# Entry of layer 1: first query stack by chunks on two queues, value tiles moved, ramp projections in sixteen pieces

**Profile.** The page is one execution under the profiler, slowest core; times in us unless marked ns, Lnnn a source line. Parts: engine busy times, 40 slices in busy tenths (PEclk is TensorE's granted clock), DMA queues, the critical chain, the costliest instruction groups (busy, mean ns, idle before and its releaser), DMA issues.

```text
span 550.3 us, 9839 instructions; the slowest of 8 cores (544.1 to 550.3 us)
## 1 busy us (share of the span) xinstructions
PE 510.5 (93%) x3480; PEld 335.7 (61%) x3480; DVE 381.1 (69%) x1008; ACT 303.4 (55%) x409; POOL 277.0 (50%) x156
## 2 busy tenths in 40 slices
PE   2699999999999999999989989989999999999995
PEld 1488797887666666764578977555454544445321
DVE  0555234447777877743699854988898998988765
ACT  0422222216666656673133223069999899899990
POOL 0311111106898979993150031429759568585731
PEclk9999999999999999999999999979999999999999
DMA  7941147613645535701866824942240340400001
GB/s 195 292 159 57 59 123 186 177 61 90 140 100 129 136 81 138 199 11 59 252 241 194 255 25 65 203 107 30 32 61 12 51 46 16 47 2 0 2 1 38
DMA packets 27486, 56.03 MB, mean 102 GB/s; under 512 B 4797, under 2 KB 16894, under 8 KB 25518
## 3 DMA queue, kind: packets, MB, share of 16 engines
q1 hardware_dynamic: 20190, 47.88, 36.8%
q10 hardware_dynamic: 7248, 7.53, 4.4%
HBM read 36.50 MB, written 7.02 MB: 79 GB/s over the span
## 4 chain that ended last, share of the span: by engine, by line
PE 37%; DVE 4%; issue 4%; ACT 4%; POOL 2%; DMA 0%; ACTq 0%; POOLq 0%; DVEq 0%
PE l_psO L1820 8%; PE l_psR L1767 8%; PE l_psB L1803 4%; PE l_psB L1798 4%; PE mid_acc L1332 3%; PE mid_psS L1343 3%; ACT l_pt L1619 2%; POOL l_pt L1564 1%; PE mid_psV L1300 1%; DVE tile_b L1651 1%; PE l_psB L1751 1%; PE l_psR L1721 1%; DVE split_w L1216 1%; PE l_psR L1836 1%; ACT l_pt L1604 1%
## 5 line engine op out<-in xcount | busy, mean ns | idle before, releaser
L1651 DVE CUSTOM_DVE_ANT_0 tile_b<-l_psR,maskN 128x400 f32<-128x400 f32 (+1 forms) x256 | 132.7, 570 | 19.7 <-PE l_psR L1767 18.7
L1564 POOL TENSOR_TENSOR l_pt<-l_pt,l_maskT 128x1024 f32<-128x1024 f32 x45 | 106.3, 2397 | 54.0 <-ACT l_pt L1604 54.0
L868 DVE TENSOR_REDUCE l_acc<-l_psR 128x1 f32<-128x424 f32 (+1 forms) x160 | 87.2, 590 | 21.5 <-PE l_psR L976 21.1
L713 POOL TENSOR_TENSOR l_pair_sums<-l_pt 128x1024 f32<-128x1024 f32 x31 | 73.5, 2377 | 22.2 <-ACT l_pt L805 21.8
L805 ACT ACTIVATE l_pt<-l_psB 128x1024 f32<-128x1024 f32 x64 | 65.5, 1026 | 26.4 <-PE l_psB L1001 11.7
L1767 PE MATMUL l_psR<-split_w,qst 64*128 64x400 f32 (+1 forms) x256 | 74.3, 417 | 5.5 <-DVE l_acc L1651 2.5
L1619 ACT ACTIVATE l_pt<-l_pt 128x1024 f32<-128x1024 f32 (+1 forms) x76 | 77.9, 1062 | 1.1 <-DVE l_pt L1677 0.5
L1767 PEld LDWEIGHTS l_psR<-split_w,qst 64*128 64x128 f32 x256 | 37.9, 186 | 58.8 <-DVE l_acc L1651 48.7
L704 POOL TENSOR_TENSOR l_tok<-hT,l_tok 128x1024 fp32r<-128x1024 f32 (+1 forms) x9 | 18.6, 2068 | 91.4 <-ACT l_tok L781 91.4
L1820 PE MATMUL l_psO<-l_pt,V 128*32 128x512 f32 (+1 forms) x416 | 59.0, 604 | 1.1 <-ACT l_pt L1619 1.0
L976 PE MATMUL l_psR<-l_kst,l_qst 128*128 128x424 f32 (+1 forms) x160 | 52.4, 385 | 3.9 <-DVE l_acc L868 2.5
(11 more groups left out here) (159 smaller groups left out, 817.3 us busy)
## 6 DMA issues: line engine op xcount, KB each, us to landing
l_kst<-l_later_keys SPq DMA_DIRECT2D x36, 264.1 KB, 4.3
mid_w<-in_w SPq DMA_DIRECT2D x32, 256.0 KB, 4.0
l_later_keys<-tile_c ACTq DMA_DIRECT2D x21, 256.0 KB, 3.4
split_w<-proj SPq DMA_DIRECT2D x48, 100.1 KB, 3.8
l_kst<-proj SPq DMA_DIRECT2D x12, 264.1 KB, 4.4
l_qst<-proj SPq DMA_DIRECT2D x64, 32.0 KB, 2.0
maskN<-in_maskN SPq DMA_DIRECT2D x2, 800.5 KB, 7.7
hT<-in_ctxT SPq DMA_DIRECT2D x2, 800.0 KB, 17.0
```

Source lines behind the costliest of these rows:

```text
L713: pool.tensor_tensor(pair_sums[:, i, :], pt[:, (full - 1) % NPT0, :], pt[:, full % NPT0, :], ALU.add).then_inc(s_pairs, 1)
L868: dve.tensor_reduce(acc[:, h % 2, qt, c:c + 1], psR[:, ring[at] % NR, 0:w], AX.X, ALU.max).then_inc(s_red, 1)
L1564: pool.tensor_tensor(probabilities(n, r), probabilities(n, r), mask_of(t, r), ALU.add).then_inc(s_padd, 1)
L1651: dve.tensor_tensor_reduce(junk[:, n % 2, 0:hi - lo], bank(at)[:, 0:hi - lo], maskN[:, qt % QT, lo:hi], 1.0, -3e38, ALU.add, ALU.max, acc[ ...
```

**Old kernel.**

| what | us |
|---|---|
| median of 3 runs | 552.53 (549.84 to 573.04) |
| the profiled execution's own time | 552.06 |
| its span, slowest of the cores | 550.3 |
| spans of the 8 cores | 544.1 to 550.3 |
| TensorE busy | 510.5 (93%) |
| VectorE busy | 381.1 (69%) |
| ScalarE busy | 303.4 (55%) |
| GpSimd busy | 277.0 (50%) |
| last row of the MLP's products on TensorE ends | 323.9 |
| first `A` of layer 1 starts | 337.86 |

**Task.**

```python
# layer 1, b = 4, l = 512, s = 1601
q = (hidden_state @ Wq + bq).reshape(b, l, KVH, GROUPS, HD).transpose(0, 2, 3, 1, 4)
k = (encoder_hidden_state @ Wk + bk).reshape(b, s, KVH, HD).transpose(0, 2, 1, 3)
v = (encoder_hidden_state @ Wv + bv).reshape(b, s, KVH, HD).transpose(0, 2, 1, 3)
scores = jnp.einsum('bkgld,bksd->bkgls', q, k) * scale
scores = scores + encoder_attention_mask[:, :, None, :, :]
attn = jax.nn.softmax(scores, axis=-1)
out = jnp.einsum('bkgls,bksd->bkgld', attn, v)
# then @ Wo + bo, the residual and a layer norm
```

**Patch.** The copies of the first query stack are split by query chunk: chunk 0 is copied as soon as it is split, one half of the stack from SyncE's queue and one from ScalarE's (there between ScalarE's work on `Q` 0 and `Q` 1), and chunk 1 by SyncE at the start of the last block; the first `A` of each pair of query tiles waits for its own chunk. Two value tiles of the middle move, one ahead of the transposes and one behind them. The ramp goes from 8 items, one after every third `A`, to 16 items, one after every second, with all query pieces ahead of the value pieces; the bias of the ramp's values, a product on TensorE before, is added by GpSimd. The load of `place` is issued earlier, GpSimd computes the low parts of the masks before it copies `place`, and ScalarE runs a one-column exponential at the start of the last block.

```diff
@@ -459,13 +459,11 @@
...
-    work = [("v", t) for t in range(T1 - RAMP_V, T1)]
-    for i, g in enumerate(RAMP_Q):
-        work[3 * i:3 * i] = [("q", g, 0), ("q", g, 1)]
+    work = [("q", g, ko) for g in RAMP_Q for ko in range(KO)] + [("v", t, half) for t in range(T1 - RAMP_V, T1) for half in range(2)]
     out = []
...
         out.append(item)
-        if item[0] == "A" and sum(x[0] == "A" for x in out) % 3 == 0 and work:
+        if item[0] == "A" and item[4] and work:
             out.append(work.pop(0))
@@ -1116,6 +1114,7 @@
...
                 sp.dma_start(wq1[:, :, :], ios["wq1"]).then_inc(s_wq1, 16)
+                sp.dma_start(placed_rows(keep), ios["place"]).then_inc(s_place_in, 16)
                 early = len(PE_KT) - RAW_LATE
@@ -1128,8 +1127,8 @@
...
         sp.wait_ge(s_zeros, 1)
-        sp.wait_ge(s_split, kq[("Q", 1)])
-        copy_queries(sp, qst, q1, 0, s_stack, (0,))
+        sp.wait_ge(s_split, kq[("Q", 0)])
+        copy_first_queries(sp, qst, q1, 0, 0, s_first)
@@ -1181,6 +1180,10 @@
...
                 mm.then_inc(s_sfree, 1)
+                if i == 0:
+                    act.wait_ge(s_zeros, 1)
+                    act.wait_ge(s_split, m)
+                    copy_first_queries(act, qst, q1, 1, 0, s_first)
@@ -1193,9 +1196,6 @@
...
                                ACT.Copy).then_inc(s_sfree, 1)
-        act.wait_ge(s_zeros, 1)
-        act.wait_ge(s_split, kq[("Q", 1)])
-        copy_queries(act, qst, q1, 0, s_stack, (1,))
@@ -1270,8 +1270,10 @@
...
             dve.tensor_tensor(x1[:, q, :], acc[:, q, :], xo[:, q, :], ALU.add).then_inc(s_x1, 1)
+        for t in range(EARLY_V, EARLY_V + 2):
+            values(t)
         dve.memset(qst[:, :, :].bitcast(F32), 0.0).then_inc(s_zeros, 1)
-        for t in range(EARLY_V, T1 - RAMP_V):
+        for t in range(EARLY_V + 2, T1 - RAMP_V):
             values(t)
@@ -1347,12 +1349,14 @@
...
+        value(EARLY_V)
         for q in range(QT):
...
             mm.then_inc(s_s, 1)
+        value(EARLY_V + 1)
         pe.wait_ge(s_sfree, na[("XT", QT - 1)])
@@ -1373,6 +1377,11 @@
...
     return [early[:, i, :] for i in range(len(PE_KT) - RAW_LATE)] + [late[:, i, :] for i in range(RAW_LATE)]
+
+
+def placed_rows(keep):
+
+    return keep["tile_b"][:, 3, 0:2 * P]
@@ -1386,6 +1395,13 @@
...
                          k1[16 * kv:16 * kv + 16, part, :].bitcast(F32)).then_inc(s_k[kv % KSLOTS], 16)
+
+
+def copy_first_queries(queue, qst, q1, e, j, s_first):
+
+    for row, part in ((0, 0), (16, 0), (48, 1)):
+        queue.dma_start(qst[64 * e + row:64 * e + row + 16, 0, j * L:(j + 1) * L].bitcast(F32),
+                        q1[16 * e:16 * e + 16, j, part, :].bitcast(F32)).then_inc(s_first, 16)
@@ -1421,7 +1437,7 @@
...
     place = sb("place", [P, 2, P], F32R)
-    placed = keep["tile_b"][:, 3, 0:2 * P].rearrange("p (a n) -> p a n", a=2)
+    placed = placed_rows(keep).rearrange("p (a n) -> p a n", a=2)
     kst = key_stacks(keep["split_w"])
@@ -1434,7 +1450,7 @@
...
     mv = keep["tile_b"][:, 2, 404:404 + 2 * QT].rearrange("p (q n) -> p q n", q=QT)
-    rstd, mhalf = sb("rstd", [P, QT]), sb("mhalf", [P, 1])
+    rstd, mhalf, one = sb("rstd", [P, QT]), sb("mhalf", [P, 1]), sb("one", [P, 1])
     psR = ps("psR", [P, NR, 512])
@@ -1471,14 +1488,13 @@
...
     raw = raw_masks(keep)
-    ramp = order(plan, "v", "q")
-    ramp = {x: i + 1 for i, x in enumerate([x for x in ramp if x[0] == "v" or x[2]])}
+    ramp = {x: i + 1 for i, x in enumerate([x for x in plan if x[0] == "v" and x[2] or x[0] == "q" and x[2] == KO - 1])}
     value = keep["tile_b"][:, 3, L:2 * L]
...
-        return max([n for x, n in ramp.items() if x[0] == "v" and x[1] in burst], default=0)
+        return sum(x[0] == "v" and x[1] <= max(burst) for x in ramp)
@@ -1502,10 +1518,11 @@
...
+        for e in range(2):
+            copy_first_queries(sp, qst, q1, e, 1, s_first[1])
         copy_queries(sp, qst, q1, 1, s_stack)
...
         copy_keys(sp, kst, k1, 1, s_k)
-        sp.dma_start(placed, ios["place"]).then_inc(s_place_in, 16)
         if RAW_LATE:
@@ -1538,23 +1555,35 @@
...
         pool.memset(mhalf[:, :], -0.5).then_inc(s_half, 1)
+        pool.memset(one[:, :], 0.0)
         pool.memset(mz[:, :, :, :].bitcast(F32), 0.0).then_inc(s_zero, 1)
+        def low_masks(i):
+            pool.wait_ge(s_mhi, i + 1)
+            pool.tensor_tensor(maskP[i][:, 1, :, :], raw[i].rearrange("p (a n) -> p a n", a=2), maskP[i][:, 0, :, :].bitcast(F32),
+                               ALU.subtract).then_inc(s_mlo, 1)
+
+        for i in range(len(PE_KT) - RAW_LATE):
+            low_masks(i)
         pool.wait_ge(s_place_in, 16)
...
             pool.tensor_scalar(raw[i], raw[i], LOWEST, None, ALU.max).then_inc(s_low, 1)
-        for i in range(len(PE_KT)):
-            pool.wait_ge(s_mhi, i + 1)
-            pool.tensor_tensor(maskP[i][:, 1, :, :], raw[i].rearrange("p (a n) -> p a n", a=2), maskP[i][:, 0, :, :].bitcast(F32),
-                               ALU.subtract).then_inc(s_mlo, 1)
+            low_masks(i)
         for item in plan:
-            if item[0] == "q" and item[2]:
+            if item[0] == "q" and item[2] == KO - 1:
                 g = item[1]
                 pool.wait_ge(s_ramped, ramp[item])
+                pool.wait_ge(s_place, 1)
                 pool.tensor_tensor(q1[:, g, 1, :], value, q1[:, g, 0, :].bitcast(F32), ALU.subtract).then_inc(s_q, 1)
+
+            elif item[0] == "v" and item[2]:
+                t, r = item[1], rows(item[1], N1)
+                pool.wait_ge(s_ramped, ramp[item])
+                pool.tensor_tensor(V1[0:r, t, :, 0:D1], V1[0:r, t, :, 0:D1], bv1[0:r, :].rearrange("p (k d) -> p k d", d=D1),
+                                   ALU.add).then_inc(s_biased, 1)
@@ -1570,12 +1599,14 @@
...
+        act.wait_ge(s_zero, 1)
+        act.activation(one[:, :], one[:, :], ACT.Exp)
         for i in range(len(PE_KT)):
...
-            if item[0] == "q" and item[2]:
+            if item[0] == "q" and item[2] == KO - 1:
                 g, n = item[1], ramp[item]
@@ -1584,7 +1615,7 @@
...
-            elif item[0] == "v":
+            elif item[0] == "v" and item[2]:
                 t, n, r = item[1], ramp[item], rows(item[1], N1)
@@ -1741,28 +1772,33 @@
...
             if k == "v" or k == "q":
-                n = ramp[item if k == "v" else (*item[:2], 1)]
-                if n > 4 and (k == "v" or not item[2]):
+                n = ramp[(*item[:2], 1 if k == "v" else KO - 1)]
+                if n > 4 and item[2] == 0:
                     pe.wait_ge(s_ramped, n - 4)
...
             if k == "v":
-                t, r = item[1], rows(item[1], N1)
-                for ko in range(KO):
-                    pe.matmul(psB[0:r, n % 4, 0:P], keep["hT"][:, ko, t * P:t * P + r], wv1[:, ko, :], start=(ko == 0), stop=False)
-                pe.matmul(psB[0:r, n % 4, 0:P], keep["ident"][:, 0:r], bv1, start=False, stop=True).then_inc(s_ramp, 1)
+                _, t, half = item
+                r = rows(t, N1)
+                for ko in range(2 * half, 2 * half + 2):
+                    mm = pe.matmul(psB[0:r, n % 4, 0:P], keep["hT"][:, ko, t * P:t * P + r], wv1[:, ko, :],
+                                   start=(ko == 0), stop=(ko == KO - 1))
+                if half:
+                    mm.then_inc(s_ramp, 1)
             elif k == "q":
-                _, g, half = item
-                for ko in range(2 * half, 2 * half + 2):
-                    mm = pe.matmul(psB[:, n % 4, 0:L], wq1[:, ko, g * P:(g + 1) * P], x1T[:, ko, :], start=(ko == 0), stop=(ko == KO - 1))
-                if half:
+                _, g, ko = item
+                mm = pe.matmul(psB[:, n % 4, 0:L], wq1[:, ko, g * P:(g + 1) * P], x1T[:, ko, :], start=(ko == 0), stop=(ko == KO - 1))
+                if ko == KO - 1:
                     mm.then_inc(s_ramp, 1)
...
                 s, half = p % SLOTS, slice(64 * e, 64 * e + 64)
+                if p == 0 and qt % 2 == c == e == 0:
+                    pe.wait_ge(s_first[qt // 2], 96)
                 if qt == c == e == 0:
-                    pe.wait_ge(s_stack[s], 128 * (p // SLOTS) + 96)
+                    if p:
+                        pe.wait_ge(s_stack[s], 128 * (p // SLOTS) + (96 if s else 0))
                     pe.wait_ge(s_k[p % KSLOTS], 96 * (p // KSLOTS + 1))
@@ -1810,7 +1846,7 @@
...
                 if n_ramp(burst) and not p:
-                    pe.wait_ge(s_ramped, n_ramp(burst))
+                    pe.wait_ge(s_biased, n_ramp(burst))
                 if t == 0 and p:
```

(5 more changed lines are left out.)

**Effect.** Change in run time: +1.4%.

The kernel became slower: 558.8 us median of 4 runs (558.27 to 559.77) against 552.13 before (549.84 the lowest), a ratio of 1.0136 with a 95% interval of 1.0101 to 1.0171. The ratio is taken over fast executions alone, without the slow one of 573.04 us before, so it is not the quotient of the two medians. One execution of the kernel after shows two kinds of cores.

A forecast was written before the change was run, and what follows sets the result against it. The entry was taken as bound by a chain from query chunks through split, copies, barrier and 32 `A` reduced by VectorE to the maxima; gains of 1.4 + 2 + 1.5, about 5 us, took 552.5 to 547.5, range 543.0 to 551.5.

The forecast's parts named there:

- The first `A` comes 1.4 us earlier: At the entry: with only chunk 0 awaited, the barrier falls near 336.3 and the first `A` at about 336.4, 1.4 us gained.
- The value tiles fill TensorE's gap around the transposes of the MLP's result: Around the transposes ahead of the first `A`: the two moved value tiles fill TensorE's gap of 0.7 us.
- The even pieces save 2 us of VectorE's stalls in the ramp: In the ramp: smaller, even pieces without the bias product cut VectorE's 2.6 us of stall to about 0.6, 2 us gained.
- The slow stretch behind the maxima shrinks, 1.5 us: Behind the maxima, where TensorE ran at 0.50: the ramp now lasts until the maxima, so part goes, 1.5 us gained.
- The sum, 5 us faster: Whole kernel: 1.4 + 2 + 1.5, about 5 us, nearly all reaching the end, 552.5 to 547.5 us.
- The strongest way to the other side: In the ramp: late second query chunk and second head's keys idle TensorE, clock falls to 0.50, 556.5 us.

**Why the prediction was wrong.**

Three terms are used below. `A` are layer 1's products of queries and keys whose row maxima VectorE takes; the ramp is the stretch in which the rest of the query and value projections stands between the first head's `A`; and the transposes of the maxima come when this head's 32 `A` are done.

The main cause, shown by runs: the change lengthens TensorE's pause ahead of layer 1's first `A` from 0.8 or 0.9 us to 1.5 to 1.8 us, after which TensorE's granted clock falls from 1.00 to 0.50 on several of the eight cores, and the thinned ramp does not let it come back before the first head's maxima are through. On six of eight cores of the profiled execution the stretch from the first `A` to the maxima's transposes took 29.4 to 30.5 us in place of 21.0; on the two others it took 19.3. With six products put into the pause and nothing else altered, the kernel took 548.34 us in place of 558.80; with the old ramp put back and the pause left, 551.72.

The step of the prediction that failed: its sum took TensorE at full clock from the first `A` to the maxima, and it put the pause that the moved value tiles open ahead of the first `A` at nothing. The low clock cost 10.1 to 11.2 us in this stretch on the six cores (29.4 to 30.5 less 19.3), more than the 5 us that the whole change was to gain.

Point by point:

- *The first `A` comes 1.4 us earlier.* It came 0.8 to 1.1 us earlier than on the cores whose clock before had held (12.2 to 12.3 us behind the MLP before, 11.1 to 11.4 after). The mechanism is right, the size a little off. With the two value tiles put back it came no earlier on seven of eight cores (12.2), and with the tiles moved but the old copies neither (12.2 to 12.3), so the gain needs both, and it comes with the pause. That the first `A` of the profiled core stands at 336.44 us, where 336.4 was forecast, is chance: this core's last MLP product began 1.15 us later than that of the core profiled before, and that core had lost 1.7 us to a low clock in the query products.
- *The value tiles fill TensorE's gap around the transposes of the MLP's result.* True, but they are missing at the end: there they had covered the time in which the second query chunk is split and the barrier is reached. ScalarE began that chunk at 334.39 us, after three DMA issues, and GpSimd ended it at 335.95, while TensorE was done at 334.64. The prediction worked out these times and did not set TensorE's own end beside them.
- *The even pieces save 2 us of VectorE's stalls in the ramp.* They saved 1.7 at full clock (21.0 to 19.3 us). This held. With the same pieces placed two at a time after every third `A`, it was 20.5 to 20.6 us where the clock did not fall behind the pause, so most of the gain comes from the even spread.
- *The slow stretch behind the maxima shrinks, 1.5 us.* It did not: from the transposes to the end it was 190.9 to 191.0 us on the cores where the clock held, against 191.1 to 191.4 on seven of eight before, and the clock still fell behind the maxima on both (0.57 in the first 6.4 us on core 2).
- *The sum, 5 us faster.* On a core whose clock holds the terms add up to about 3 us. The kernel with the six products in the pause, at 548.34 us with the clock held, is 3.6 us below the 551.93 of the kernel before beside it, which would lie in the forecast range; the change as it was forecast does not.
- *The strongest way to the other side.* It named a fall of the clock within the ramp, with 556.5 us, but had late copies of the second chunk and the second head's keys as its trigger, and priced the slower products at a third of TensorE's 15.05 us, beside a wait of 4 us. The trigger was the pause ahead of the ramp, and the price was 29.7 - 19.3 = 10.4 us on the profiled core, since nearly the whole ramp ran at 0.50. So its 556.5 us came near the measured 558.8 partly by luck. The range ended at 551.5 and left this case out, though the profile before had two cores whose clock fell in the query products, after two short waits of 0.9 and 0.7 us. There those products took 5.41 us in place of the 3.68 us that they take at full clock after the change, and the first `A` came 14.0 us behind the MLP in place of 12.2. That was a warning that waits of this length at this place are at the edge. The first of these waits, and the clock behind it, kernel before, core 6, timeline and stretches:

```profile
325.18 1.23 PE L1354 MATMUL mid_psS<-consts,x 128*128 128x128 f32 x8 [0.87 <-DVE x L1272]
```

```profile
327.60:330.90 3.30, 3.30 (x9) 2.55 (x9) 0.17 (x1) 0.37 (x1) 0.94 (x1) 0.50 0.91 93
```

The Trainium skill bears on this. In "TensorE: Matmul & The Clock Gate", Part 1, it says that "the default state is throttled, and activity releases the throttle", and its table has two states, 1.2 and 2.4 GHz. The trace agrees: the granted clock stands at 0.50 or 1.00, and the stretches that lie between hold a change. The Trainium skill says in the same part that the monitor runs freely and does not start anew with a kernel. By that rule equal pauses may or may not set off a fall, and the trace agrees: with a pause of 1.5 us the clock fell on cores 0 and 6 and held on cores 2 and 4. The Trainium skill's section "HAM oscillation — how this bites in real kernels", on the same page, describes a TensorE that throttles in DMA waits between bursts of products and starts each burst slow; here one pause of 1.80 us was followed by 34.1 us at 0.50 on the profiled core, as the clock did not come back in the ramp behind it.

**What to carry to other kernels.**

Work on TensorE that lies between two dependent steps also keeps its clock up; before moving it into another gap, write down TensorE's end beside the arrival of what it will wait for next, and cost the new pause as a possible fall of the clock on the slowest of eight cores, not as its own length. Where the pause cannot be avoided, products whose result nobody reads can be worth their time: six of them, 1.5 us of work, made the fastest kernel of all here. Thinning TensorE's work so that another engine became the bound saved little (1.7 us here) and took away the reserve with which a fallen clock was regained (10 us here, against 1 to 4 us with the old ramp). Look at the clock of every core: a mean of 0.96 on six cores beside 0.99 on two pointed to the cause before any experiment.

**What the runs showed of the hardware.**

- A busy share near 1 did not bring the clock back: in the changed kernel TensorE was busy for 27.17 of 27.90 us at 0.50 and stayed there. In the ramp the products `A` use half of the array's rows each (64x400), the pieces all of them.
- Whether the clock comes back in the ramp changed with a small step of the spread: with two pieces after every third `A` it was back 3.4 us after the fall on three cores and 10.2 us after it on a fourth, with the same two after every fourth it stayed at 0.50 for 30.7 to 41.0 us on all five cores where it fell.
- Pauses of 0.45 to 0.6 us (six products added) and 0.8 us (tiles put back) ahead of the first `A` set off no fall at the ramp in the 8 cores traced of each, nor did 0.8 to 0.9 us in the kernel before. After 1.5 to 1.8 us the clock fell on 6 of 8 cores with the change and on 4 of 8 with the old ramp, after 2.6 to 2.7 us on 7 of 8.
- The fall is not seen at once: in the changed kernel the first 0.4 to 2.1 us behind the pause still ran at 1.00. With a pause of 2.6 to 2.7 us it came within the pause on two cores.
